# A DLRM tower on one core: the first MLP layer in two steps of two output tiles, its seventh input tile as two 64-row matmuls in two banks

**Profiler page.** The page is one execution under the profiler, slowest core; times in us unless marked ns, Lnnn a source line. Parts: engine busy times, 40 slices in busy tenths (PEclk is TensorE's granted clock), DMA queues, the critical chain, the costliest instruction groups (busy, mean ns, idle before and its releaser), DMA issues.

```text
span 1346.4 us, 45492 instructions
## 1 busy us (share of the span) xinstructions
PE 1239.7 (92%) x17376; PEld 491.6 (37%) x17376; DVE 931.1 (69%) x801; ACT 934.4 (69%) x6893; POOL 740.4 (55%) x934
## 2 busy tenths in 40 slices
PE   1578889999999999999999999998999999999999
PEld 0112233344334433344333434333333433333333
DVE  0246577889884657788886566787886646889980
ACT  0156566686765667788776667798885758889981
POOL 7866545555556655655655665556565665561100
PEclk9989899999999999999999999999999999999999
DMA  4121212222221212222222221221322212221200
GB/s 158 25 59 42 58 39 78 70 51 78 80 60 38 79 37 57 78 58 77 58 72 66 58 58 39 75 61 54 82 73 59 78 38 57 77 56 45 81 22 1
DMA packets 34200, 81.81 MB, mean 61 GB/s; under 512 B 12144, under 2 KB 12672, under 8 KB 33856
## 3 DMA queue, kind: packets, MB, share of 16 engines
q1 hardware_dynamic: 13472, 57.88, 14.2%
q0 software_dynamic: 20480, 21.01, 7.7%
q10 hardware_dynamic: 32, 0.01, 0.0%
HBM read 78.84 MB, written 0.01 MB: 59 GB/s over the span
## 4 chain that ended last, share of the span: by engine, by line
PE 74%; DVE 8%; issue 7%; ACT 6%; POOL 3%; another core or an unknown queue 1%; DMA 0%; DVEq 0%; ACTq 0%
PE Ups L762 32%; PE Ups L755 16%; PE Zps L782 15%; PE Ups L804 7%; DVE P L698 5%; ACT PB L599 5%; PE Ups L741 2%; DVE PB L687 2%; POOL VN L579 2%; PE Ups L811 2%; ACT V L611 1%; POOL rest L576 1%; DVE zB L669 0%; ACT P L618 0%
## 5 line engine op out<-in xcount | busy, mean ns | idle before, releaser
L599 ACT ACTIVATE PB<-PB 128x64 f32<-128x64 f32 x3344 | 801.6, 242 | 184.3 <-DVE PB L687 163.7
L698 DVE TENSOR_TENSOR P<-Ups,V 128x1024 f32<-128x1024 f32 x504 | 602.6, 1218 | 266.7 <-PE Ups L762 199.3
L579 POOL DMA_INDIRECT stage<-tbl,idx x512 | 484.9, 947 | 386.8 <-PE Ups L762 164.2
L762 PE MATMUL Ups<-V,wf 64*32 64x512 f32 x8384 | 642.4, 601 | 33.2 <-DVE P L698 11.0
L599 ACT ACTIVATION_READ_ACCUMULATOR PB<-PB 128x1 f32 x3344 | 629.3, 188 | 0.0
L687 DVE TENSOR_TENSOR PB<-Ups,VN 128x1024 f32<-128x1024 f32 x256 | 311.8, 1219 | 109.0 <-PE Ups L755 49.0
L755 PE MATMUL Ups<-wf,V 64*32 64x512 f32 x4096 | 349.7, 600 | 21.5 <-issue 9.8
L782 PE MATMUL Zps<-P,sel 64*32 64x512 f32 x4192 | 343.3, 595 | 2.5 <-issue 2.4
L762 PEld LDWEIGHTS Ups<-V,wf 64*32 64x32 f32 x8384 | 195.1, 106 | 338.9 <-issue 175.6
L579 POOL DMA_INDIRECT VN<-tbl,idx x128 | 121.5, 949 | 87.5 <-PE Ups L762 39.8
L755 PEld LDWEIGHTS Ups<-wf,V 64*32 64x32 f32 x4096 | 102.3, 107 | 180.5 <-issue 111.6
(11 more groups left out here) (25 smaller groups left out, 135.8 us busy)
## 6 DMA issues: line engine op xcount, KB each, us to landing
wf<-w_units SPq DMA_DIRECT2D x84, 640.0 KB
stage<-tbl,idx POOLq DMA_INDIRECT x512
VN<-tbl,idx POOLq DMA_INDIRECT x128
w1s<-w SPq DMA_DIRECT2D x1, 1792.0 KB
w2s<-w SPq DMA_DIRECT2D x1, 512.0 KB
idx<-ids SPq DMA_DIRECT2D x1, 320.0 KB, 3.1
z<-dense_t SPq DMA_DIRECT2D x4, 32.0 KB
y<-z ACTq DMA_DIRECT2D x4, 2.0 KB
```

The costliest lines, as they stand in the source:

```text
L579: pool.indirect_dma_start(out=natural_rows(m, t)[:, D * f:D * f + D], out_offset=None, in_=tables[field][:, :], in_offset=bass.IndirectOff ...
L599: last = act.activation(p, p, ACT.Copy, accum_out=zB[:, t, at:at + 1])
L698: dve.tensor_tensor(p, Ups[:, slot, :, :rows], v, ALU.mult).then_inc(mul_done, 1)
L762: last = pe.matmul(Ups[out, slot, bank, :size], wf[rows, c % W_SLOTS, at + 32 * strip:at + 32 * strip + 32], V[rows, v_slot(g, pair), :siz ...
```

**Starting point.**

| | us |
|---|---|
| time, median of 3 runs | 1350.97 (1350.19 to 1352.47) |
| profiled execution's own time | 1348.24 |
| span of the profile | 1346.4 |
| TensorE busy | 1239.7 (92%) |
| VectorE busy | 931.1 (69%) |
| ScalarE busy | 934.4 (69%) |
| GpSimd busy | 740.4 (55%) |

**Computes.**

```python
e = stack([tbl_f[ids[:, f]] for f in range(40)], axis=1)           # 2048 x 40 x 64
viW = einsum('bpd,pde->bpe', e[:, i_idx], W)                        # 780 pairs, each its own 64x64 W
z = einsum('bpe,bpe->bp', viW, e[:, j_idx])                         # 2048 x 780
h = concatenate([z, dense_ctx], axis=1)                             # 2048 x 796
h = maximum(h @ W_top1 + b_top1, 0)                                 # 796 x 512
h = maximum(h @ W_top2 + b_top2, 0)                                 # 512 x 256
y = h @ W_top3                                                      # 256 x 1
```

**Change tried.** A step of the first layer now makes two output tiles, one in each bank of its slot, so a group has two steps of the first layer and five MLP steps in all, 14 units apart. For each output tile six tiles of z are multiplied at full height. Tile 0 comes last, as a matmul of 64 rows for each output tile: rows 0 to 63 for bank 0, rows 64 to 127 for bank 1. So that either half holds all of tile 0's data, the dense rows are loaded twice and the 4-row strips of each half are copied by DMA into the other, and `w1` is laid out to match. ScalarE reads the two banks with two activations. The schedule counts a first-layer step as 11.1 us.

```diff
-MLP_STEPS = N1 // P128 + N2 // P128 + 1
+L1_STEPS, L2_STEPS = 2, N2 // P128
+MLP_STEPS = L1_STEPS + L2_STEPS + 1
+LAYER3 = MLP_STEPS - 1
+STRIP_ROWS = 2 * PART_ENDS[0]
+DENSE_LOADS = 2 * 3
...
-MLP_APART = 10
+MLP_APART = 14
...
-        return 6.15 if step[2] < 4 else 3.6 if step[2] < 6 else 0.7
+        return 11.1 if step[2] < L1_STEPS else 3.6 if step[2] < LAYER3 else 0.7
...
+def outs_before(g, x):
+
+    return g * (4 + L2_STEPS + 1) + (2 * x if x < L1_STEPS else 4 + x - L1_STEPS)
...
-                        sp.dma_start(z[DENSE_ROW:DENSE_ROW + DENSE, z0_tile(g), :SIZES[g]],
-                                     dense_t[:, FIRST_ROW[g]:FIRST_ROW[g] + SIZES[g]]).then_inc(dense_loaded, 16)
+                        for half in range(2):
+                            at = D * half + DENSE_ROW
+                            sp.dma_start(z[at:at + DENSE, z0_tile(g), :SIZES[g]],
+                                         dense_t[:, FIRST_ROW[g]:FIRST_ROW[g] + SIZES[g]]).then_inc(dense_loaded, 16)
+                            for at in (0, 32):
+                                source, to = D * (1 - half) + at, D * half + at + STRIP_ROWS
+                                sp.dma_start(z[to:to + STRIP_ROWS, z0_tile(g), :],
+                                             z[source:source + STRIP_ROWS, z0_tile(g), :]).then_inc(dense_loaded, 16)
...
-                    if x < 4:
-                        act.activation(h1[:, x, :rows], out, ACT.Relu, bias=b1s[:, x:x + 1]).then_inc(mlp_out, 1)
+                    if x < L1_STEPS:
+                        for bank in range(2):
+                            n = 2 * x + bank
+                            act.activation(h1[:, n, :rows], Ups[:, slot, bank, :rows], ACT.Relu,
+                                           bias=b1s[:, n:n + 1]).then_inc(mlp_out, 1)
...
-                elif x < 4:
+                elif x < L1_STEPS:
                     if x == 0:
                         pe.wait_ge(consts_loaded, 16 * 5)
-                        pe.wait_ge(dense_loaded, 16 * (g + 1))
-                    ready = [s for s in Z_STEPS if s[1] == g]
-                    tiles = [(None, z0_tile(g))] + [(s, k) for s in ready for k in z_tiles(s)]
-                    for n, (s, k) in enumerate(tiles):
-                        if x == 0 and s:
-                            pe.wait_ge(z_done, Z_COUNT[s])
-                        last = pe.matmul(Ups[:, slot, 0, :size], w1s[:, k % ZT, P128 * x:P128 * (x + 1)], z[:, k, :size],
-                                         start=n == 0, stop=n == ZT - 1)
+                    tiles = [(s, k) for s in Z_STEPS if s[1] == g for k in z_tiles(s)]
+                    for bank in range(2):
+                        n = 2 * x + bank
+                        for i, (s, k) in enumerate(tiles):
+                            if n == 0:
+                                pe.wait_ge(z_done, Z_COUNT[s])
+                            pe.matmul(Ups[:, slot, bank, :size], w1s[:, k, P128 * n:P128 * (n + 1)], z[:, k, :size],
+                                      start=i == 0, stop=False)
+                    if x == 0:
+                        pe.wait_ge(dense_loaded, 16 * DENSE_LOADS * (g + 1))
+                    for bank in range(2):
+                        n, half = 2 * x + bank, slice(D * bank, D * bank + D)
+                        last = pe.matmul(Ups[:, slot, bank, :size], w1s[half, 0, P128 * n:P128 * (n + 1)],
+                                         z[half, z0_tile(g), :size], start=False, stop=True)
                     last.then_inc(mlp_done, 1)
```

More of the change, by code:

```diff
@@ L622, in _ @@
                     if g > 1:
-                        act.wait_ge(mlp_done, (g - 2) * MLP_STEPS + 4)
+                        act.wait_ge(mlp_done, (g - 2) * MLP_STEPS + L1_STEPS)
                     act.copy(z[:, z0_tile(g), :rows], Zps[:, 0, :rows]).then_inc(z0_copied, 1)
@@ L627, in _ @@
                     if g:
-                        act.wait_ge(mlp_done, (g - 1) * MLP_STEPS + 4)
+                        act.wait_ge(mlp_done, (g - 1) * MLP_STEPS + L1_STEPS)
                     if g and 2 * x - 1 == H2:
@@ L643, in _ @@
                     act.wait_ge(mlp_done, g * MLP_STEPS + x + 1)
-                    if x < 4:
-                        act.activation(h1[:, x, :rows], out, ACT.Relu, bias=b1s[:, x:x + 1]).then_inc(mlp_out, 1)
-                    elif x < 6:
-                        act.activation(z[:, H2 + x - 4, :rows], out, ACT.Relu, bias=b2s[:, x - 4:x - 3]
-                                       ).then_inc(mlp_out, 1)
+                    if x < L1_STEPS:
[3 more added lines that the diff above has]
+                                           bias=b1s[:, n:n + 1]).then_inc(mlp_out, 1)
+                    elif x < LAYER3:
+                        n = x - L1_STEPS
+                        act.activation(z[:, H2 + n, :rows], out, ACT.Relu, bias=b2s[:, n:n + 1]).then_inc(mlp_out, 1)
                     else:
                         act.copy(z[:, H2, :P128], out[:, :P128]).then_inc(mlp_out, 1)
-                        act.wait_ge(mlp_out, (g + 1) * MLP_STEPS)
+                        act.wait_ge(mlp_out, outs_before(g + 1, 0))
                         act.dma_start(y[FIRST_ROW[g]:FIRST_ROW[g] + rows, :].rearrange("(t n) o -> t (n o)", n=P128),
@@ L728, in wait_slot @@
                 else:
-                    pe.wait_ge(mlp_out, g * MLP_STEPS + x + 1)
+                    pe.wait_ge(mlp_out, outs_before(g, x + 1))
             for step in PE_STEPS:
@@ L806, in _ @@
                     last.then_inc(mlp_done, 1)
-                elif x < 6:
+                elif x < LAYER3:
+                    n = x - L1_STEPS
                     for k in range(4):
-                        if x == 4:
-                            pe.wait_ge(mlp_out, g * MLP_STEPS + k + 1)
-                        last = pe.matmul(Ups[:, slot, 0, :size], w2s[:, k, P128 * (x - 4):P128 * (x - 3)],
+                        if n == 0:
+                            pe.wait_ge(mlp_out, outs_before(g, 0) + k + 1)
+                        last = pe.matmul(Ups[:, slot, 0, :size], w2s[:, k, P128 * n:P128 * (n + 1)],
@@ L815, in _ @@
                     for k in range(2):
-                        pe.wait_ge(mlp_out, g * MLP_STEPS + 5 + k)
+                        pe.wait_ge(mlp_out, outs_before(g, L1_STEPS + k + 1))
                         for t in range(TILES[g]):
@@ L847 @@
             row, tile = z_place(2 * n + block, half)
-            w1[row, tile] = W1[first[i] + j]
+            if tile:
+                w1[row, tile] = W1[first[i] + j]
+            else:
+                for to in range(2):
+                    away = row // D != to
+                    w1[D * to + row % D + STRIP_ROWS * away, tile] = W1[first[i] + j]
     for k in range(B_ROWS):
@@ L854 @@
     pairs = F * (F - 1) // 2
-    w1[DENSE_ROW:DENSE_ROW + DENSE, 0] = W1[pairs:]
+    for at in (DENSE_ROW, D + DENSE_ROW):
+        w1[at:at + DENSE, 0] = W1[pairs:]
     arrays = {
```

**After the run.** The edit hardly moved the run time (+0.41%).

The changed kernel takes 1355.32 us (median of 15 runs, 1352.17 to 1358.79), the kernel before 1350.19 us beside it (1345.49 to 1353.62). The ratio is 1.0041, with a 95% interval of 1.0028 to 1.0053: slower by 0.4%, about 5 us. In the three sets that kernel took 1348.9, 1338.8 and 1338.6 us, so ratios are compared here, not microseconds of different sets.

What follows compares the result with a forecast made beforehand. TensorE was taken as the bound: 26 matmuls for 28 save 1.73 us a group, 6.9 us over four groups, against 1 us allowed for the new order; forecast 1345.0 us, range 1341.5 to 1350.5.

Steps and rivals of the forecast that it cites:

- the 1 us allowed for the new order: Middle of the kernel: newly marked gathers, small transfers and shifted ScalarE work cost 1 us, as VectorE and ScalarE have slack.
- The whole saving on TensorE's path: First layer, four groups: all 6.9 us saved by the pairs lie on TensorE's path and shorten the kernel.
- The pairs: First layer: two 64-row halves run side by side and cost one matmul, 0.865 us, saving 1.73 us a group.
- The last two steps: First layer at the kernel's end, where nothing else runs: 1.73 us of the saving is sure.
- No wait for z in the tail: Last first layer: late z tiles needed 3.46 us into the step, their copy done at 1.15 us, so no wait.
- The way to the other side: Halves of a pair don't overlap and longer blocks delay gathers and sums some 3 us: 1354 us; slower given 0.09.

**Why the prediction was wrong.**

The forecast was 1345.0 us, 0.4% faster, with a range up to 1350.5 us. The changed kernel took 1355.32 us, 0.4% slower than the 1350.19 us of the kernel before.

**The main cause: two copies in ScalarE's order.** The change makes the host's schedule place transposes and gathers anew. Two transposes then had their copies of V on ScalarE right behind four mix copies (2.5 us) and part of a block of row sums. Each held one of the three PSUM slots, TensorE stood for 3.9 and 2.6 us, and in the trace of the changed kernel it ran a stretch at half clock after both. With only these two copies put in front of the mix copies the changed kernel took 1335.07 us against 1338.57 us of the kernel before, ratio 0.9979, where it had been 1.0041. The difference of 0.0062, 8.4 us, is more than the whole loss. With full-height matmuls in place of the pairs the same move took the ratio from 1.0055 to 0.9992, a difference of 0.0063.

**The step that failed: the 1 us allowed for the new order.** The prediction saw that the gathers would be marked anew and ScalarE's work would shift, and said that VectorE and ScalarE "have the slack for this in the middle", by their busy time of 21.9 and 25.1 us in 40. It allowed 1 us. The two stalls that the new order brought measured 8.4 us. A mean busy share says nothing of what stands in front of one copy. ScalarE was busy in 9.93 of the 10 us around the first stall, and 69% of the span.

**The whole saving on TensorE's path: wrong, too.** The prediction put all 6.9 us that the pairs were to save on TensorE's path. It was read from a TensorE that is busy in nearly all of each window. But that engine's records are 0.6 us long and start every 0.054 us in a main unit, so a pause shorter than about half a microsecond shows as busy. The number of instructions tells more. This is a window of the kernel before (window, length, then busy us and instructions of TensorE, its weight loads, VectorE, ScalarE and GpSimd; granted clock, DMA share, GB/s):

```profile
600.00:700.00 100.00, 97.17 (x1523) 41.40 (x1522) 81.65 (x70) 80.66 (x649) 60.43 (x74) 1.00 0.24 64
```

From 1240 to 1310 us the same kernel was busy for all 70.00 us with 1304 instructions, which is 0.0537 us each, with no pause. At that pace, and with six groups of transposes at 0.59 us, the 1523 instructions from 600 to 700 us are 84 us of work. So 16 of 100 us are pauses, where the busy time admits 3. The Trainium skill says so in "Perfetto Trace Analysis", section "Identifying the Most-Contended Engine": busy time of matmuls is a poor measure of how near TensorE is to its limit. This trace agrees, with 84 us of work under 97.17 us of busy time, though the page's reason points the other way: there pipelined instructions look smaller than they are, and here the busy time is larger than the work. A saving on an engine that pauses a sixth of its time can be swallowed by the next pause.

**The pairs: right in kind, mis-sized.** The forecast took a pair of 64-row matmuls for one matmul, 0.865 us, and the saving for 6.9 us in all. A pair took 1.06 us, and a long step 11.56 us, where one of full height took 12.12 us: 0.56 us less in each of eight steps, 4.5 us. What follows a pair lost some of it: with the two copies moved, the second layer at the end took 7.08 us with pairs and 6.88 without. The end of the kernel received 2 to 3 us (ratio 0.9979 with pairs, 0.9992 without, both with the two copies moved; medians 1335.07 and 1338.01 us). Where the rest went was not isolated; the pauses above are the likely taker. The last two steps were called sure for 1.73 us, and the tail of both layers became 0.91 us shorter.

**No wait for z in the tail: right.** The prediction said that TensorE would not wait there for the last sums. The chain shows the first layer running through in 23.12 us.

**The way to the other side** that the prediction named, halves that don't overlap and gathers 3 us late, would have ended at 1354 us. The measured time is near it by luck. The halves of a pair do overlap, and late gathers do not stop the changed kernel: from 100 us on, no wait of TensorE is put down to a gather.

**The sum as it stands,** in ratios to the kernel before: long steps in the new order, without the two stalls, 0.9992, which its interval of 0.9981 to 1.0003 doesn't tell from 1; the pairs -0.0013; the two stalls, as they measured in the kernel with full-height steps, +0.0063. That makes 1.0042, and 1.0041 was measured. The same order with short steps and both stalls in it took 1342.36 against 1338.83 us, ratio 1.0028: it takes neither long steps nor pairs to be slower.

**What stays open.** The two stalls are not the only way in which an order costs time. The kernel before with its MLP steps 14 units apart was slower by 0.0023 though its waits for V added up to no more, and the changed kernel with its steps 10 units apart had only the first of the two stalls and the same ratio, 1.0042.

**What to carry to other kernels.**

Where one schedule fixes the order of several engines, a change in the length of a step changes the order of everything behind it. Compare the two orders on the engine that frees the buffers before pricing the change, and look for short, urgent work behind long, unhurried work. After a loss, read TensorE's waits by releaser: here taking away two stalls of 3.9 and 2.6 us gave back more than all of it, and moving one entry for each made a slower kernel a faster one. For TensorE, count instructions in a window; don't trust the busy time.

**What the runs showed of the hardware.**

Two matmuls of 64 rows by 128 columns, on the two halves of the rows and on two banks, took 1.06 us as a pair of four float32 instructions. Four instructions of full height in the same place took 1.72 us. The Trainium skill tells of such overlap in "TensorE: Matmul & The Clock Gate", part "Packing small matmuls", section "The mechanism": matmuls on different row groups of the array run at the same time. The trace agrees, but the overlap isn't whole: 0.865 us would be. What followed a pair in the tail took 0.20 us longer than without it (10.50 against 10.30 us for 24 instructions, 7.08 against 6.88 for 16).

After a pause of 3.92 us TensorE's clock was down from 2.4 to 1.2 GHz: the three steps behind it took 1.96, 1.71 and 1.68 us, and the next 0.86 us. In the kernel with its steps 10 units apart, the window of 10 us that holds the same pause shows a granted clock of 0.68. The Trainium skill, in "TensorE: Matmul & The Clock Gate", section "What's actually happening", says that the gate gives half the clock after idleness and the full one after activity; the trace agrees. So a stall costs more than it lasts: the first of the two cost 8.4 - 2.6 = 5.8 us for 3.9 us of waiting.

How much more differs from trace to trace. With full-height long steps the same pause of 3.92 us cost 7.2 - 2.6 = 4.6 us. After the second pause, of 2.57 us, the changed kernel shows a granted clock of 0.83 from 1128 to 1138 us, and the one with full-height steps, after 2.6 us, shows 1.00 there.
